# One PE signal for two edge items, one for a pair's key/value products, one per chunk for outer, up and down products

**Trace summary.** One profiled execution on the slowest core, in us unless ns is written; L12 is line 12 of the kernel. 1 busy time (PEld: TensorE's weight loads), 2 busy tenths in 40 slices (PEclk: granted clock), 3 DMA queues, 4 the chain that ended last, 5 costly groups with the idle time before them and its releaser, 6 DMA issues.

```text
span 4361.8 us, 38810 instructions
## 1 busy us (share of the span) xinstructions
PE 2552.2 (59%) x8271; PEld 1693.4 (39%) x8271; DVE 1932.1 (44%) x4916; ACT 850.2 (19%) x2245; POOL 2098.8 (48%) x2189
## 2 busy tenths in 40 slices
PE   3436255556555555654656666666665663544999
PEld 3324133333333333333334444334443441114887
DVE  6844344445444444544333333333333355775222
ACT  1213211011111111110011111011111105981222
POOL 4444544544454454454554544555445525753343
PEclk7668577777767777766676776667776776776999
DMA  4426322322222232233333333333333325860111
GB/s 146 128 66 172 87 76 74 87 76 76 81 77 80 74 87 78 75 90 88 104 103 100 110 102 103 105 94 106 100 102 108 96 57 170 246 210 21 53 57 47
DMA packets 259970, 426.68 MB, mean 98 GB/s; under 512 B 73682, under 2 KB 165748, under 8 KB 259764
## 3 DMA queue, kind: packets, MB, share of 16 engines
q0 software_dynamic: 96592, 260.07, 22.5%
q1 hardware_dynamic: 163300, 165.80, 12.1%
HBM read 337.21 MB, written 88.48 MB: 98 GB/s over the span
## 4 chain that ended last, share of the span: by engine, by line
PE 37%; issue 18%; another core or an unknown queue 17%; DVE 16%; ACT 6%; DVEq 2%; SPq 2%; DMA 2%; POOL 0%; POOLq 0%; ACTq 0%
PE bank L2012 18%; PE bank L910 4%; PE bank L919 4%; PE bank L1993 4%; DVE G L1639 3%; PE bank L2030 3%; DVE acc L1655 2%; PE bank L2028 2%; PE bank L1963 1%; DMA shared<-xnT_d 1%; DVEq L1014 1%; ACT L625 1%; ACT G L633 1%; ACT G L635 1%
## 5 line engine op out<-in xcount | busy, mean ns | idle before, releaser
L1226 POOL DMA_INDIRECT G<-tab_d,sidx x1632 | 1543.1, 946 | 1589.2 <-PE bank L2012 966.6
L2012 PE MATMUL bank<-G,ident 128*128 128x264 f32 x3264 | 1148.3, 506 | 1110.1 <-issue 590.7
L2012 PEld LDWEIGHTS bank<-G,ident 128*128 128x128 f32 x3264 | 746.4, 244 | 1507.4 <-issue 982.1
L1655 DVE TENSOR_TENSOR acc<-acc,bank 128x264 f32 x816 | 348.1, 427 | 1208.9 <-remote 833.7
L1639 DVE TENSOR_TENSOR G<-G,bank 128x1024 f32<-128x1024 f32 x408 | 491.1, 1214 | 1.8
L1993 PE MATMUL bank<-kvw,shared 128*128 128x512 f32 x392 | 251.0, 799 | 129.1 <-DMA shared<-xnT_d 98.2
L1881 ACT ACTIVATE bank<-work 128x196 f32<-128x196 f32 x51 | 17.2, 337 | 1464.8 <-DVE work L1626 1464.8
L1963 PE MATMUL bank<-G,acc 128*128 128x264 f32 x392 | 136.5, 507 | 181.2 <-ACT acc L1799 73.4
L1993 PEld LDWEIGHTS bank<-kvw,shared 128*128 128x128 f32 x392 | 103.3, 272 | 250.5 <-issue 234.9
L1556 DVE TENSOR_TENSOR shared<-bank,bkv 128x512 f32<-128x512 f32 x98 | 65.5, 689 | 255.2 <-remote 94.3
L1963 PEld LDWEIGHTS bank<-G,acc 128*128 128x128 f32 x392 | 92.7, 248 | 211.6 <-issue 115.0
(11 more groups left out here) (398 smaller groups left out, 3270.7 us busy)
## 6 DMA issues: line engine op xcount, KB each, us to landing
G<-tab_d,sidx POOLq DMA_INDIRECT x1632
acc<-x_in SPq DMA_DIRECT2D x98, 256.0 KB, 2.7
shared<-xnT_d SPq DMA_DIRECT2D x98, 256.0 KB
accP_d<-acc SPq DMA_DIRECT2D x100, 132.0 KB
tab_d<-acc SPq DMA_DIRECT2D x49, 260.0 KB
xnT_d<-acc SPq DMA_DIRECT2D x49, 256.0 KB
mix_d<-acc SPq DMA_DIRECT2D x49, 256.0 KB, 2.1
G<-mix_d SPq DMA_DIRECT2D x49, 256.0 KB
```

The lines of the kernel that those rows point to most:

```text
L1226: g.indirect_dma_start(out=G[:, s, t, 0:TR], out_offset=None, in_=tab_d, in_offset=bass.IndirectOffsetOnAxis(ap=sidx[:, s, t:t + 1], axis= ...
L1655: v.tensor_tensor(a, a, bank[1 + i % NSB][:, 0:ROW], ALU.add).then_inc(sum_added, 1)
L2012: last = te.matmul(bank[1 + i % NSB][:, 0:ROW], ident[:, :], G[:, s, i * IT + k, :], start=(k == 0), stop=(k == IT - 1))
```

**Timings so far.**

| what | value |
|---|---|
| time, median of 3 runs | 4380.28 us (4379.04 to 4385.8) |
| the profiled execution's own time | 4363.66 us |
| its span | 4361.8 us |
| mean granted TensorE clock | 0.72 of full |
| busy PE / DVE / ACT / POOL | 2552.2 / 1932.1 / 850.2 / 2098.8 us |
| the chain that ended last, by engine | PE 37%, issue 18%, another core or an unknown queue 17%, DVE 16%, ACT 6% |

**Task.**

```python
xn = _layernorm(x, axis=-1)
# graph attention (src, dst include one loop per node)
alpha = leaky_relu(a_src[src] + a_dst[dst], negative_slope=0.2)
ex = exp(alpha - segment_max(alpha, dst)[dst])
w = ex / segment_sum(ex, dst)[dst]
agg = segment_sum(xp[src] * w[..., None], dst)      # xp: (n, 4, 64)
# linear attention and its MLP, over all nodes, 8 heads of 32
k, v = _ln(k, kln_g, kln_b), _ln(v, vln_g, vln_b)
kv = einsum('bhnd,bhne->bhde', k, v) / HW
ret = einsum('bhnd,bhde->bhne', q, kv) + xn
mix = gelu(ret @ w1 + b1) @ w2 + b2 + xn
x = x + elu(agg + bias) + mix                        # then a routed MLP
```

**Change tried.** What is signalled, and what waits for it.

TensorE attaches the increment of `oe_used` to the second item of each two only, of `kv_mm` to the last product of a pair only, of `kv_acc` to the second pair's outer products only (by 2), and of `m_up` and `m_down` to a chunk's last pair only. The waits on these semaphores are counted anew.

```diff
@@ SyncE: same in three places @@
-                sp.wait_ge(kv_mm, 2 * q)
+                sp.wait_ge(kv_mm, q)
@@ gather @@
-                        pool.wait_ge(oe_used, IC * (c - 2) + t // IT + 2)
+                        pool.wait_ge(oe_used, IC // 2 * (c - 2) + t // 4 + 1)
@@ add_bias @@
+                dve.wait_ge(kv_mm, q + 1)
                 for t in (0, 1):
-                    dve.wait_ge(kv_mm, 2 * q + t + 1)
@@ add_sum @@
-                dve.wait_ge(oe_used, IC * c + i + 1)
+                if i % 2 == 0:
+                    dve.wait_ge(oe_used, IC // 2 * c + i // 2 + 1)
@@ kv_product @@
-                    last.then_inc(kv_mm, 1)
+                last.then_inc(kv_mm, 1)
@@ kv_sums(q, s, signal=1), mix_up and mix_down likewise @@
-                last.then_inc(kv_acc, 1)
+                if signal:
+                    last.then_inc(kv_acc, signal)
@@ sum_item @@
-                last.then_inc(oe_used, 1)
+                if i % 2:
+                    last.then_inc(oe_used, 1)
@@ edge_pe @@
+            def told(mode, k):
+                return 1 if mode == "mix_last" else 2 * k
-                    kv_sums(q - 2, 0)
-                    kv_sums(q - 1, 1)
+                    kv_sums(q - 2, 0, 0)
+                    kv_sums(q - 1, 1, 2)
-                    mix_up(m, k, c)
+                    mix_up(m, k, c, told(mode, k))
-                    mix_down(m, k)
+                    mix_down(m, k, told(mode, k))
```

More of the change, by code:

```diff
@@ L1124, in keep_sums @@
                 for j in range({"kv": 2, "kv_last": 1}.get(mode, 0)):
-                    settled(sp, kv_mm, 4 * c + 2 * (NK0 + j) + 2)
+                    settled(sp, kv_mm, 2 * c + (NK0 + j + 1))
                     load_xt(2 * c + (NK0 + j + 1))
@@ L1993, in kv_product, with kv_sums @@
                         last = te.matmul(pbank[t][:, :], xtk[:, k, t * P:t * P + P], kvw[:, k, :], start=(k == 0), stop=(k == 1))
-                    last.then_inc(kv_mm, 1)
-            def kv_sums(q, s):
+                last.then_inc(kv_mm, 1)
+            def kv_sums(q, s, signal=1):
                 kvs = kv_at[s]
@@ L2012, in sum_item, with mix_up @@
                     last = te.matmul(bank[1 + i % NSB][:, 0:ROW], ident[:, :], G[:, s, i * IT + k, :], start=(k == 0), stop=(k == IT - 1))
-                last.then_inc(oe_used, 1)
-            def mix_up(m, k, c):
+                if i % 2:
+                    last.then_inc(oe_used, 1)
+            def mix_up(m, k, c, signal):
                 pe.wait_ge(xtm_in[k], 16 * (c - MIX0) + 16)
@@ L2020, in mix_up, with mix_down @@
                         last = te.matmul(ubank[k][:, f * D:f * D + D], wm[:, i, f * P:f * P + P], xtm[k][:, i, :], start=(i == 0), stop=(i == 1))
-                last.then_inc(m_up, 1)
-            def mix_down(m, k):
+                if signal:
+                    last.then_inc(m_up, signal)
+            def mix_down(m, k, signal):
                 pe.wait_ge(m_act, m + 3)
@@ L2030, in mix_down @@
                         last = te.matmul(part, hT[:, k, i, t * P:t * P + P], w2m[:, i, :], start=False, stop=(i == 1))
-                last.then_inc(m_down, 1)
+                if signal:
+                    last.then_inc(m_down, signal)
+            def told(mode, k):
+                return 1 if mode == "mix_last" else 2 * k
             def edge_pe(c, s, u, mode):
```

**Estimate beforehand.** The edge loop was taken as bound by the handshake between the items' sums and their adds, with TensorE's signals late. Gains of 415 and 70 us less losses of 165 and 30 gave 290 us, so 4090 us, between 3780 and 4450.

**Effect.** New time over old: 1.0105, so slower.

The changed kernel takes 4425.98 us (median of 10 runs, 4408.83 to 4440.87), the kernel before in the same comparison 4379.46 us (10 runs). The ratio is 1.0105, with a 95% interval of 1.0083 to 1.0127: slower by 1%, some 46 us, clear of the noise, where 4090 us was predicted.

The account below looks back on a forecast made before the run.

Parts of the forecast that it names:

- a gain from fewer late signals: Edge loop and key/value and MLP signals: halving TensorE's late signals saves about 415 us and perhaps 70 us, 485 in sum.
- a loss of overlap between sums and adds: Edge loop: TensorE waits for a pair's first add, 0.65 us more per undisturbed pair, 165 us over five pairs in 51 chunks.
- if a late signal keeps its price, half of the 833.7 us goes: Adds in the edge loop: halving the signals removes half of their idle time on late ones, about 415 us.
- The some 6 us read for one late signal: Edge loop, later in a chunk: each TensorE signal arrives about 6 us late once the lateness begins.
- The strongest way to the other side: Edge loop: stalls belong to stretches of time and stay, all eight pairs lose 0.65 us, 4675 us; chance of slower 0.21.
- a gain of 70 us: Key/value and MLP signals: fewer late ones save perhaps 70 us, only guessed.
- a loss of 30: Key/value and MLP pairs: the first bias add waits for both products, one 0.69 us add more 44 times, 30 us.

**Why the prediction was wrong.**

The prediction was a gain from fewer late signals, less a loss of overlap between sums and adds. The second mechanism was right, the first was wrong, and so the sign was.

The main cause of the measured 46 us is the lost overlap. There are two PSUM banks, and with one signal for two items VectorE adds neither bank before both are summed, and TensorE starts the next two only when the first add is done. An undisturbed pair of items takes 2.75 us instead of 2.06 to 2.15. With the items' signal alone made one for two, the kernel took 4420.25 us, 0.91% more than before (interval 0.58% to 1.24%), which is most of the whole 1.05%.

The step that failed is "if a late signal keeps its price, half of the 833.7 us goes", 833.7 us being the time for which the adds sat idle until a signal of TensorE that came late. With half of the signals the adds waited 773.8 us for late ones, in 117 waits instead of 173. The price belongs to the time in which GpSimd gathers: with half of the tiles gathered in the kernel before, these waits fell to 387.5 us and the time to 3701 us; with 4 of 32 tiles gathered they were gone and it took 3134 us. And with the old number of the sums' signals put back on a semaphore that nobody waits for, the waits of the changed kernel stayed as they were (759.2 us in 112) and the time rose by 20.7 us, 51 ns for a signal if all of it is put down to them. The some 6 us read for one late signal were near the mark for the kernel before (4.1 to 6.6 us in the median after 8 to 24 us of gathering), but they are no fixed price: with half of the signals it was 7.3 to 8.4 us after 12 to 24 us.

The loss of overlap was given right for a pair, 0.65 us against 0.5 to 0.7 measured early in a key/value chunk, and as 165 us for the whole. Little of it showed, because most of it falls into time that the gathers set anyway. GpSimd cannot gather two chunks ahead before the first pair has freed the buffer; its 32 gathers, 1.25 us apart, then take 40 us and with its own waits 44 in both kernels. Late signals hold the sums back until GpSimd, after 20 to 24 gathers in most chunks, has to wait for them itself, and then they come through. So what pairs 1 to 4 lose, 2.4 us in a key/value chunk and 3.1 us in an MLP chunk, has shrunk to 0.7 and 0.0 us at the end of pair 7. The last pair then loses 1.5 us more, and from its end to the next chunk's sums 0.3 us come back in a key/value chunk and 1.4 us in an MLP chunk; why more comes back there was not looked into. In sum a key/value chunk became 1.9 us longer and an MLP chunk not at all. That the gathers hide the loss is read from the traces, and one pair of runs bears it out: with 4 of 32 tiles gathered, where nothing is hidden, the change cost 269 us (3133.82 to 3402.95 us).

The strongest way to the other side had been named: stalls that belong to stretches of time while the gathers land, with 4675 us. Its mechanism is in the main the one found. Its size is off by 249 us, because it let all eight pairs of each chunk pay in full beside a stall that stays as long, while late in a chunk the stall swallows most of what the early pairs lose. Of the chances, 0.76 stood on a gain; a loss of 1% lies between the outcomes that had 0.21 (slower) and 0.03 (the same). That 4426 us lies inside the stated 3780 to 4450 us is owed to the width of that range, not to a step that held.

The key/value and MLP signals had been put down for a gain of 70 us, a guess, and a loss of 30. Changed alone they made the kernel 0.41% slower (0.21% to 0.60%), about 17 us: in sum a loss came, not the gain of 40 us. Which of them costs it, and whether a gain hides in the sum, stays open.

**What to carry to other kernels.**

An increment on a matmul was nearly free here (51 ns, if all of a 20.7 us difference is put down to 408 of them), and a wait that gathers two products into one is not: with two banks, one signal for both turns overlap into taking turns. Before a wait is divided among the events that end it, look whether its length follows their number or the time in which something else runs; chunks without that other work, such as the last ones of this loop, can stand in the same trace. And a loss in a loop that another engine paces shows only in part, so a small net change can hide a large price: the change cost 269 us where few gathers were left, and 46 us in the whole kernel.

**What the runs showed of the hardware.**

TensorE's signals to VectorE and GpSimd become late while GpSimd issues indirect gathers without a pause, from about 8 us of gathering on. From the trace of the kernel before, for each of the 816 items: the time from the end of its last matmul to the start of its add, by how long GpSimd had been issuing gathers 1.25 us apart when the matmul ended. An item's add also has to wait for the add before it, so the last line counts from whichever came later, the item's own sums or the end of that add.

```
gathering for (us)   not     0-4    4-8    8-12   12-16   16-24   24-32
items                160     258    194    88     25      78      13
median delay, us     0.45    0.40   0.53   5.88   9.32    11.39   8.62
without that wait    0.22    0.22   0.53   4.14   6.01    6.57    0.37
```

A single late signal thus costs 4 to 7 us between 8 and 24 us of gathering; the larger medians hold the wait for the signal before it too. In the changed kernel, where each signal stands for two items, the last line reads 0.2 us up to 8 us of gathering, 1.5 us from 8 to 12, 7.3 us from 12 to 16 and 8.4 us from 16 to 24: fewer signals, each of them late by more.

The end of a matmul is modelled in the profile, so matmuls that really end late would look the same. Against this stands that TensorE began the next item's sums at 1533.85 us, while the signal of the item before them, modelled to end at 1532.14, is recorded only at 1538.75, 0.2 us before its add. That does not settle it.

The signals from VectorE to TensorE stayed quick in the same stretch: TensorE starts 0.05 us after the end of the add that it waits for (1569.99 + 0.43 us for the first add, then 1570.47). Nor were the gathers themselves behind: in the 47 chunks looked at a gather's last packet landed 2.3 to 5.0 us after its issue, 2.4 us in the median. Through which path the signals are held up, and whether the issue of the gathers or their bytes do it, was not tried and stays open.
